# Second layer's low weight halves made ahead in the first expert stage, and two reciprocal roots moved between ScalarE and VectorE

### Which function is being tuned?

```python
# attn0: softmax attention, one head of 128. ffn0: of the two best of 8 experts the one with the higher index, gelu
# attn1: linear attention, 16 heads of 8:
def attn1(x, W_qkv):
    q, k, v = split(x @ W_qkv.T)                       # to heads of 8
    l2 = lambda t: t / max(norm(t, axis=-1), 1e-12)
    q, k = softplus(l2(q)), softplus(l2(k))
    kv, ksum = einsum('bhnd,bhnc->bhdc', k, v) * 8 ** -0.5, k.sum(2) + 1e-6
    return einsum('bhnd,bhdc,bhn->bhnc', q, kv, 1 / einsum('bhnd,bhd->bhn', q, ksum))
def ffn1(x, router_W, router_b, W1, b1, W2, b2):       # best of 8 experts, scaled by its softmax gate
    ...
    return gate * (relu(x @ W1[e] + b1[e]) @ W2[e] + b2[e])
def layernorm(x):
    return (x - mean(x)) / sqrt(var(x) + 1e-5)
for attn, ffn in ((attn0, ffn0), (attn1, ffn1)):
    xn = layernorm(x)
    x = x + attn(xn) * silu(ffn(xn))
```

### What does the change do?

- Low halves of the second layer's weights: in the first expert stage, 16 pieces (two for each expert) are loaded in float32 (`part_load`, SyncE's queue) and as float16 high halves (`part_high`, GpSimd's queue) into a buffer that the first attention used; VectorE subtracts (`part_low`) beside every second tile; SyncE stores the low halves in DRAM (`part_store`). After the second norm's sums two loads bring them all back. The 16 loads and 16 subtractions in the second attention go. The first tile load of the first expert stage waits for the last product of the attention.
- Second attention: the Square of the Newton step moves from ScalarE to VectorE as one more product; Exp loses its bias, and the scale goes into the constants that follow. The state step drops from three instructions to two.
- Second norm: 1/std comes from VectorE alone, a seed from the bits and three Newton steps. ScalarE's table load moves behind the stage's normalising, and four of its eight Silus move between the units.

```diff
--- before.py
+++ after.py
...
@@ -67,6 +68,8 @@
...
     y_d = [nc.dram_tensor(f"experts_y_{l}", (NT * P, D), F32, kind="Internal").ap() for l in range(2)]
+    lo_d = nc.dram_tensor("second_layer_low", (2, E, P, FF), F16, kind="Internal").ap()
...
@@ -161,6 +162,11 @@
...
         w_in = h16[:, :, :, :, :].rearrange("p a b c n -> p (a b c n)").bitcast(F32).rearrange("p (s n) -> p s n", n=FF)
+        part_in = tv[:, 0:2 * FF].rearrange("p (s n) -> p s n", s=2)
+        part_hi, part_lo = (tv[:, (2 + i) * FF:(3 + i) * FF].bitcast(F16).rearrange("p (s n) -> p s n", s=2)
+                            for i in range(2))
...
@@ -307,6 +315,20 @@
...
+            def part_load(n):
+                w = (fw1, fw2)[n % 2][n // 2]
+                past(sp_, PART["lo"], n - 1)
+                if n % 2:
+                    dst, src = part_in[:, 1, :].rearrange("p (c d) -> p c d", c=C), w.rearrange("(c p) d -> p c d", p=P)
+                else:
+                    dst, src = part_in[:, 0, :], w
+                sp_.dma_start(dst, src).then_inc(PART[f"in{n % 2}"], 16)
+            def part_store(n):
+                sp_.wait_ge(PART["lo"], n + 1)
+                sp_.dma_start(lo_d[n % 2, n // 2], part_lo[:, n % 2, :]).then_inc(PART[f"out{n % 2}"], 16)
             def experts(l):
@@ -318,10 +340,20 @@
...
                                   allow_slow_non_contiguous=True).then_inc(L[l][f"ld{r}"], 16)
+                sp_.wait_ge(L[l]["routed"], 4)
                 for i in range(4):
                     sp_.wait_ge(L[l][f"scat{i}"], 16 * NT // 4)
+                if l == 0:
+                    sp_.wait_ge(L[0]["pv"], NT)
                 for s in range(MT):
                     step(s)
+                    if l == 0 and s >= 7 and s % 2 and (s - 7) // 2 < 2 * E:
+                        part_load((s - 7) // 2)
+                    if l == 0 and s >= 11 and s % 2:
+                        part_store((s - 11) // 2)
+                if l == 0:
+                    for n in range((MT - 10) // 2, 2 * E):
+                        part_store(n)
@@ -337,7 +369,12 @@
...
             load_b2(1)
-            load_pieces(1)
+            sp_.wait_ge(L[1]["added"], NU)
+            for w, t in enumerate((w1_16, w2_16[:].rearrange("p e h c d -> p e h (c d)"))):
+                for i in range(2):
+                    sp_.wait_ge(PART[f"out{i}"], 16 * E)
+                sp_.dma_start(t[:, :, 1, :], lo_d[w].rearrange("e p n -> p e n")).then_inc(PART["back"], 16)
             experts(1)
@@ -414,6 +451,18 @@
...
                 S = L[l]
+                def part_high(n):
+                    past(pool, PART["lo"], n - 1)
+                    if n == 0:
+                        pool.wait_ge(S["pv"], NT)
+                    w = (fw1, fw2)[n % 2][n // 2]
+                    if n % 2:
+                        dst, src = part_hi[:, 1, :].rearrange("p (c d) -> p c d", c=C), w.rearrange("(c p) d -> p c d", p=P)
+                    else:
+                        dst, src = part_hi[:, 0, :], w
+                    g.dma_start(dst, src).then_inc(PART[f"hi{n % 2}"], 16)
                 for s in range(MT):
@@ -422,6 +471,8 @@
...
                                              oob_is_err=False).then_inc(S[f"st{r}"], 16)
+                    if l == 0 and s % 2 == 0 and s // 2 < 2 * E:
+                        part_high(s // 2)
@@ -460,6 +511,9 @@
...
                     past(act, S["lo"], u - 1)
+                    if l == 1 and u == 0:
+                        for i in range(2):
+                            act.wait_ge(PART[f"out{i}"], 16 * E)
                     x = unit(x_sb, u)
@@ -480,22 +534,26 @@
...
                             normalised(2 * j + p, j, p)
-                    if within(j + 1, NJ):
+                    if l == 0 and within(j + 1, NJ):
                         inv_std(j + 1)
+                    if l == 1 and within(j + 2, NJ):
+                        for p in range(2):
+                            silu_of(2 * j + 4 + p)
                     if within(j - 1, NJ):
...
-                if l == 1:
-                    for u in range(NU):
+                if l == 0:
+                    inv_std(0)
+                else:
+                    for u in range(4):
                         silu_of(u)
-                    nc.scalar.preload_act_table_set("natural_log_exp_and_others")
-                inv_std(0)
                 for j in range(NJ):
...
                 if l == 1:
+                    nc.scalar.preload_act_table_set("natural_log_exp_and_others")
                     act.wait_ge(S["under_top"], 2)
@@ -559,7 +617,7 @@
...
-                    past(act, S["step"], 4 * (h - 2) + 1)
+                    past(act, S["step"], 5 * (h - 2) + 1)
                     a.activation(sq[:, i, :, :], qkv[:, :, 0:2 * D], ACT.Square).then_inc(S["sq_v"], 1)
@@ -569,19 +627,17 @@
...
                     r = ss[:, i, 1, :]
-                    act.wait_ge(S["step"], 4 * h + 2)
+                    act.wait_ge(S["step"], 5 * h + 2)
                     a.activation(r, ss[:, i, 0, :], ACT.Ln, scale=2.0 ** 30).then_inc(S["r0"], 1)
-                    act.wait_ge(S["r0"], 3 * h + 1)
-                    a.activation(r, r, ACT.Exp, scale=-0.5, bias=half30[:, 0:1]).then_inc(S["r0"], 1)
-                    act.wait_ge(S["r0"], 3 * h + 2)
-                    a.activation(ss[:, i, 2, :], r, ACT.Square).then_inc(S["r0"], 1)
+                    act.wait_ge(S["r0"], 2 * h + 1)
+                    a.activation(r, r, ACT.Exp, scale=-0.5).then_inc(S["r0"], 1)
...
                     x = qk_n[:, p, KH * i:KH * i + KH, :]
-                    a.activation(x, x, ACT.Exp).then_inc(S["exp"], 1)
+                    a.activation(x, x, ACT.Exp, scale=2.0 ** 15).then_inc(S["exp"], 1)
                     act.wait_ge(S["exp"], h + 1)
...
@@ -754,6 +809,28 @@
...
+                def rstd_from_bits(j):
+                    y, w = nw_y[:, j % 2, :], nw_w[:]
+                    first = (1 + 3 * NEWTON) * j
+                    past(dve, S["xn"], 2 * KU * (j - 1))
+                    dve.wait_ge(S["norm_step"], NORM_STEPS * (j + 1))
+                    v.tensor_scalar(y.bitcast(I32), nw_v[:].bitcast(I32), -0.5, float(RSQRT_SEED + 7 * 2 ** 22),
+                                    ALU.mult, ALU.add).then_inc(S["newton"], 1)
+                    for i in range(NEWTON):
+                        dve.wait_ge(S["newton"], first + 3 * i + 1)
+                        v.tensor_tensor(w, y, y, ALU.mult).then_inc(S["newton"], 1)
+                        dve.wait_ge(S["newton"], first + 3 * i + 2)
+                        v.scalar_tensor_tensor(out=w, in0=w, scalar=-0.5 / D, in1=nw_v[:], op0=ALU.mult, op1=ALU.mult
+                                               ).then_inc(S["newton"], 1)
+                        dve.wait_ge(S["newton"], first + 3 * i + 3)
+                        v.scalar_tensor_tensor(out=y, in0=w, scalar=1.5, in1=y, op0=ALU.add, op1=ALU.mult
+                                               ).then_inc(S["newton"], 1)
+                    dve.wait_ge(S["newton"], first + 3 * NEWTON + 1)
+                    v.scalar_tensor_tensor(out=shift[:, j % 2, :], in0=nw_a[:], scalar=-0.5, in1=y,
+                                           op0=ALU.mult, op1=ALU.mult).then_inc(S["rstd"], 1)
                 def normalised(u):
@@ -784,10 +861,12 @@
...
                         variance(j + 1)
+                        if l == 1:
+                            rstd_from_bits(j + 1)
                     if j == NJ - 1:
...
                     halves(2 * j, 0)
-                    if within(j + 1, NJ):
+                    if l == 0 and within(j + 1, NJ):
                         rstd(j + 1)
@@ -799,7 +878,7 @@
...
                 variance(0)
-                rstd(0)
+                (rstd, rstd_from_bits)[l](0)
                 for j in range(NJ):
@@ -993,18 +1072,20 @@
...
                                     ).then_inc(st, 1)
-                    dve.wait_ge(st, 4 * h + 1)
+                    dve.wait_ge(st, 5 * h + 1)
                     v.tensor_scalar(norm2, norm2, L2_EPS * L2_EPS, None, ALU.max).then_inc(st, 1)
...
                     norm2, r, w = (ss[:, i, n, :] for n in range(3))
-                    dve.wait_ge(S["r0"], 3 * h + 3)
-                    v.scalar_tensor_tensor(out=w, in0=w, scalar=-0.5, in1=norm2, op0=ALU.mult,
+                    dve.wait_ge(S["r0"], 2 * h + 2)
+                    v.tensor_tensor(w, norm2, r, ALU.mult).then_inc(st, 1)
+                    dve.wait_ge(st, 5 * h + 3)
+                    v.scalar_tensor_tensor(out=w, in0=w, scalar=-(2.0 ** 29), in1=r, op0=ALU.mult,
                                            op1=ALU.mult).then_inc(st, 1)
-                    dve.wait_ge(st, 4 * h + 3)
+                    dve.wait_ge(st, 5 * h + 4)
                     v.scalar_tensor_tensor(out=r, in0=w, scalar=1.5, in1=r, op0=ALU.add, op1=ALU.mult).then_inc(st, 1)
-                    dve.wait_ge(st, 4 * h + 4)
```

(38 more changed lines are left out.)

### Where does the old version spend its time?

The page is one execution under the profiler, slowest core; times in us unless marked ns, Lnnn a source line. Parts: engine busy times, 40 slices in busy tenths (PEclk is TensorE's granted clock), DMA queues, the critical chain, the costliest instruction groups (busy, mean ns, idle before and its releaser), DMA issues.

```text
span 698.6 us, 18420 instructions
## 1 busy us (share of the span) xinstructions
PE 500.3 (72%) x5427; PEld 408.3 (58%) x5428; DVE 527.2 (75%) x1213; ACT 515.4 (74%) x1163; POOL 330.4 (47%) x338
## 2 busy tenths in 40 slices
PE   1237889999997999999202373777676899999900
PEld 0135567777786888898201351555455788889800
DVE  3866879999994777677379768789988676777728
ACT  3995677888887777677378864789988676767737
POOL 2600000677772767767400410777750276767720
PEclk9975999999999999999855555799999999999965
DMA  7999000133313453433350460222223035433257
GB/s 258 328 247 206 0 2 1 56 107 105 109 65 61 86 88 80 85 80 76 111 194 1 47 75 19 81 83 94 79 83 62 24 76 88 90 78 83 62 192 291
DMA packets 109950, 69.13 MB, mean 99 GB/s; under 512 B 79195, under 2 KB 93601, under 8 KB 109889
## 3 DMA queue, kind: packets, MB, share of 16 engines
q1 hardware_dynamic: 90048, 47.28, 26.7%
q0 software_dynamic: 19840, 21.07, 12.8%
HBM read 30.93 MB, written 33.18 MB: 92 GB/s over the span
## 4 chain that ended last, share of the span: by engine, by line
PE 32%; DVE 25%; ACT 13%; issue 11%; POOL 11%; DMA 4%; SPq 1%; DVEq 1%; ACTq 0%; POOLq 0%
PE bank L1142 11%; PE bank L1141 10%; POOL sorted_rows L411 10%; PE bank L1143 9%; ACT tv L466 3%; ACT slots L475 3%; DVE ss L993 2%; DMA w<-experts_y 2%; ACT pt L622 2%; DVE stats L726 2%; POOL experts_y L422 2%; DVE w L1114 1%; DVE x_sb L1121 1%; DVE pt L972 1%; DVE x_sb L716 1%
## 5 line engine op out<-in xcount | busy, mean ns | idle before, releaser
L422 POOL DMA_INDIRECT experts_y<-prob,ids x156 | 171.3, 1098 | 108.8 <-DVE prob L1084 63.9
L411 POOL DMA_INDIRECT sorted_rows<-xn,pos x128 | 132.8, 1037 | 162.8 <-DVE pos L912 124.4
L622 ACT ACTIVATE pt<-bank,b 128x256 f32<-128x256 f32 x312 | 122.4, 474 | 58.6 <-PE bank L1143 38.4
L1141 PE MATMUL bank<-w,h 128*128 x624 | 121.0, 218 | 5.3 <-DVE h L1078 3.9
L1142 PE MATMUL bank<-w,h 128*128 x624 | 118.4, 218 | 0.1
L1143 PE MATMUL bank<-w,h 128*128 x624 | 118.4, 218 | 0.0
L1141 PE MATMUL bank<-xgt,w 128*128 128x256 f16 x312 | 85.1, 273 | 6.0 <-DVE h L1076 3.7
L1143 PE MATMUL bank<-xgt,w 128*128 128x256 f16 x312 | 85.1, 273 | 0.0
L1142 PE MATMUL bank<-xgt,w 128*128 128x256 f16 x312 | 85.0, 273 | 0.0
L1074 DVE CAST h<-pt 128x512 f16<-128x512 f32 x78 | 35.7, 458 | 50.0 <-ACT pt L622 50.0
L1141 PEld LDWEIGHTS bank<-w,h 128*128 128x128 f16 x624 | 60.3, 97 | 15.5 <-issue 12.4
(11 more groups left out here) (195 smaller groups left out, 1453.6 us busy)
## 6 DMA issues: line engine op xcount, KB each, us to landing
sorted_rows<-slots SPq DMA_DIRECT2D x2, 5031.0 KB, 36.4
w<-experts_y SPq DMA_DIRECT2D x16, 512.0 KB, 7.0
x_sb<-in_L_attn_x SPq DMA_DIRECT2D x8, 512.0 KB, 6.6
h<-in_L_ffn_w SPq DMA_DIRECT2D x16, 256.0 KB
h<-in_L_ffn_W SPq DMA_DIRECT2D x16, 256.0 KB, 3.0
out<-x_sb SPq DMA_DIRECT2D x16, 256.0 KB, 2.7
experts_y<-prob,ids POOLq DMA_INDIRECT x156
w<-in_L_ffn_w POOLq DMA_DIRECT2D x16, 128.0 KB, 27.4
```

Of the source, the lines that this page charges most:

```text
L411: g.indirect_dma_start(rows_d[l][:, :], bass.IndirectOffsetOnAxis(pos[:, t:t + 1], 0), xn16[:, t, :], None).then_inc(L[l][f"scat{t % 4}"], 16)
L422: g.indirect_dma_start(y_d[l][:, :], bass.IndirectOffsetOnAxis(ids[:, r, t:t + 1], 0), y_sb[:, s % 4, t, :], None, bounds_check=NT * P - 1 ...
L622: a.activation(h32[:, g, c * TS:c * TS + TS], bank[:, 2 + 2 * (r % 2) + g, c * TS:c * TS + TS], ACT.Gelu if l == 0 else ACT.Relu, bias=b1[ ...
L1141: pe.matmul(out, left(0), right(0), start=start, stop=False)
```

### What were the times without the change?

| what | us |
|---|---|
| runs | 697.51, 701.03, 702.61 |
| profiled execution, its own time | 700.35 |
| its span | 698.6 |
| TensorE busy | 500.3 (72%) |
| VectorE busy | 527.2 (75%) |
| ScalarE busy | 515.4 (74%) |
| GpSimd busy | 330.4 (47%) |
| mean granted TensorE clock | 0.887 |

### Did it help?

Change in run time: +4.2%.

| | before | after |
|---|---|---|
| median, us | 701.4 (4 runs) | 730.25 (4 runs, 728.29 to 731.14) |
| ratio | | 1.0418, interval 1.0371 to 1.0464 |
| span of the profiled execution, us | 698.6 | 728.7 |

The account below looks back on a forecast made before the run. Limits: TensorE in the first expert stage, VectorE in the second attention, VectorE's wait for ScalarE opening the second norm. -3.1 - 2.5 + 1.5 + 1.5 + 0.5, about -2 to -2.5 us, gave 698.5 us, range 690 to 707.

Parts of the forecast that it names:

- The subtractions in the first expert stage: First expert stage: sixteen subtractions of 0.69 us mostly fit VectorE's 9 idle us in 30; +1 to +1.5 us.
- strongest way to end slower: First expert stage: GpSimd's issues and 10 MB traffic delay subtractions or scatters, VectorE stalls; about 710 us; over 1% slower 0.15.
- GpSimd's issues: First expert stage: sixteen extra issues take most of GpSimd's room between scatters; +0.5 us.
- First tile load behind the attention's last product: Start of first expert stage: load issued at 214.10 must now follow the last attention product after 215.33; +1.5 us.
- Second norm: VectorE's 4.71 us wait and three steps go, eleven dependent steps (2.3 us) come, later pairs mostly fit; -3.1 us.
- Second attention: Subtraction and shorter state step save, two added products cost; net 0.1 to 0.25 us a block, 16 blocks; -2.5 us.
- the dropped Squares off the path: Second attention: the ScalarE Squares that go were held to be off the path; no saving counted.

### Why was the prediction wrong?

The forecast was 698.5 us (690 to 707), no change to speak of; measured was 730.25. Its sum had five terms.

**The subtractions in the first expert stage: forecast +1 to +1.5 us, measured +34.6 us. This is the step that failed.** The forecast put sixteen subtractions of 0.69 us against VectorE's 9 idle us in 30 and asked, for its sum, only whether the work fits. It does: with the loads and stores issued in time the same sixteen subtractions waited 0.9 us. What was missed is when their operands arrive. VectorE takes its instructions in order, so a subtraction that waits also holds the casts of the hidden activations behind it, and TensorE behind those: VectorE stood 39.7 us in 16 waits, and TensorE's wait for VectorE's second low half of the hidden values went from 1.7 to 29.4 us in this stage. Of the 34.6 us, 26.7 are more idle time of TensorE; in the other 7.9 it was busy longer with the same products (122.9 against 115.0 us), at a granted clock of 0.93 in the stage instead of 1.00. That ScalarE and VectorE queues are strictly first in, first out is also what the Trainium skill states ("TensorE: Matmul & The Clock Gate", section "Architectural detail: the array is 16× 32×32, not 1× 128×128"); the trace agrees: after the wait that ended at 282.59 the cast and both low halves ran one behind the other with no idle time.

**The main cause is the place of the loads and stores in SyncE's queue.** A piece can be subtracted when its float32 load has landed and when the store of the piece two before it has freed the buffer. That load (of piece n) and that store (of piece n-2) were issued behind the slot numbers of tile 7+2n, which wait for the scatter of tile 1+2n to free their buffer, while VectorE wants both at tile 4+2n. For piece 5, counted from 0, the load was issued 1.94 us before VectorE was ready (277.90 against 279.84), the store 0.4 us before; the subtraction started 2.75 us late. The waiting itself could be read before the change: the queue stood 39.8 us in 30 waits for scatters in this stage, without harm as long as only loads with up to six tiles of lead stood behind it. The repetition shows the price: the subtractions came every 8.09 us (239.94 to 361.22 for fifteen steps), in a stage whose two tiles took about 6.1 us before (119.67 / 39 x 2). Issuing both two tiles earlier, with the same bytes and work, brought the kernel from 730.25 to 700.66 us. Moving only the loads left 727.84 us (one run) with 34.8 us of waits for the stores; freeing only the buffers, by six instead of two, left 727.33 us (one run) with 38.8 us of waits, 31.4 of them named after the loads. Each of the two late transfers hid the other.

The forecast did name late subtractions, with the hidden activations held up behind them, as its strongest way to end slower, at 0.8 us a piece, for 710 us. The chain of the stall was right, but it was left out of the sum, the price was too low (34.6 / 16 = 2.2 us a piece), and it blamed traffic and GpSimd's issues. Traffic was not it: with loads and stores both issued earlier the DMA share rose to 0.97 in a stretch of 30 us and TensorE was still 27.13 us busy there, where the changed kernel had 24.50 in a like stretch at 0.62. GpSimd was not it: the high half of piece 5 was issued at 272.29, 10 us before its subtraction, and the waits went with nothing of GpSimd's changed.

**First tile load behind the attention's last product: forecast +1.5, measured +2.4.** Right in kind: issued at 215.96 instead of 214.10, first expert product at 220.11 instead of 217.70. The time from the issue to the product grew too, from 3.6 to 4.15 us. It cost more than this border shows: TensorE waited 4.2 us there instead of 2.0, and its first products then ran at the lower clock (last section), which the forecast had not counted.

**GpSimd's issues: forecast +0.5; the gap from the stage's last bias sum to the first Silu of the second norm grew by 1.6,** from 9.11 to 10.71 us. It was 10.56 us with loads and stores issued earlier, and 9.10 with the low halves made beside the second attention as before. The trace places it: ahead of the last tile's two scatters GpSimd pauses 1.90 us (1.59 with the earlier issues), where before it was 0.30. The profile names nothing that it waits for; why it pauses stays open.

**Second norm: forecast -3.1, measured -1.8.** The first root came 3.0 us earlier after the first sum (14.1 to 11.1 us), as forecast. Each of the three later pairs costs VectorE 1.7 us more, and of this 1.2 us in all showed: the loop from the first root to VectorE's last normalising went from 40.2 to 41.4 us.

**Second attention: forecast -2.5, measured -6.7.** Sized too low. A block went from 6.75 to 6.46 us, above the forecast of 0.1 to 0.25 us; about 2.1 us more came after the last block's reduce, where one subtraction (0.69 us) had stood; the rest of it was not taken apart. With the subtractions kept in the attention, the new root and state step alone made it 1.0 us shorter, though VectorE was busy there 2.9 us longer (112.4 against 109.5). So, by difference, 5.6 of the 6.7 us come from taking the subtractions and their loads out. In the same two traces VectorE's waits for ScalarE's part of the root, which ended with the Square before, fell from 5.0 us in 5 to 3.0 us in 3. The forecast had the dropped Squares off the path, and these waits speak against it; whether the Squares give the 1.0 us was not tried by itself.

With loads and stores issued earlier the first expert stage still takes 8.3 us more than before (127.97 against 119.67). In 3.7 us of them TensorE was busy longer with the same products (118.7 against 115.0 us, granted clock 0.97 against 1.00). In 3.1 more it waited for tiles' loads (3.4 against 0.3 us), and in 1.4 for nothing that the profile shows (2.1 against 0.7 us). With 1.9 and 1.5 us at the stage's ends this makes 11.7 us, against 8.9 that the norm and the attention give and 0.3 behind them. The trace of that kernel is 2.5 us longer than the one before; the medians, 700.66 and 699.84 us, are not told apart (ratio 1.0008, interval 0.9983 to 1.0033).

### What carries over to other kernels?

Work moved into another engine's idle time needs a second sum: when does each operand land, and what stands ahead of its DMA in the issuing queue? A load or store put into the queue of a pipelined loop inherits the waits of the loop's own loads, here a ring of six freed by scatters. Put it far enough ahead that its landing, not its issue, comes before the use. To issue a DMA early and wait for its semaphore late is also a rule of the Trainium skill ("DMA: Bandwidth & Descriptors", section "Rules for kernel authors"), and here two tiles of lead were worth 27.6 us of span. When a wait is named after one transfer and another that is needed too is issued just ahead of it, as here 0.5 to 1.6 us apart, mending the named one only changes the name.

### What did the runs show of the hardware?

The rows of SyncE's queue last 0.4 to 2.9 us between 262 and 290 us and do not show the transfer: the load with a row from 277.90 to 279.40 and the store with one from 279.44 to 279.95 were the last that piece 5 waited for, and VectorE could go only at 282.59. The Trainium skill warns of this ("Perfetto Trace Analysis", section "Per-instruction lifecycle: what the profiler-reported window actually captures": a DMA's data movement falls outside the window), and the number agrees.

TensorE's clock was lower where it had waited. Two rows of the stage from 245 to 275 us, before and after the change (the third column from the end is the granted clock, as a share of 2.4 GHz):

```profile
245.00:275.00 30.00, 29.04 (x354) 25.26 (x353) 21.22 (x39) 21.25 (x49) 21.98 (x21) 1.00 0.48 86
...
245.00:275.00 30.00, 22.92 (x245) 19.72 (x243) 17.01 (x32) 14.87 (x34) 18.22 (x20) 0.85 0.72 123
```

So after the change part of this stretch was run at the lower level of 1.2 GHz; with loads and stores issued earlier it was 1.00 again in the same stretch. The start of the stage keeps its loss in all four traces in which the first tile load waits for the attention's last product. TensorE stands idle 3.5 to 4.2 us there, and then ten or more products take up to 0.42 us each. In the two traces without this wait it stands 2.0 us, and the same products take 0.27 to 0.28 us, full speed. With loads and stores issued earlier the granted clock was 0.72 in the stage's first 12.4 us and 1.00 in the rest. By that share this cost about 12.4 x 0.28 = 3.5 us, an estimate, of the 3.7 us that TensorE is busy longer in that kernel's stage. No run took out this wait alone, so that the longer idle time lowers the clock is what the six traces suggest, not a cause tested by itself.
